# Column vectors from ScalarE's queue, keys first, late projections by halves, and other dummy products in a four-layer kernel

## The diff under test

The column vectors are loaded from ScalarE's queue instead of SyncE's. ScalarE runs a small Identity activation first (`ti`), on a constant that GpSimd sets. The loads and the products of layer 0's keys and queries come ahead of the context's cross keys (f0). The own-row products of value and receptance in layer 3 are made per half of 128 tokens (vx0, vx1, rx0, rx1); value is accumulated in bank C instead of A. The dummies h6 grow from 4 to 6 products, and h7 (4 products) goes. Some steps of each engine change places.

```diff
@@ LOAD_ORDER
-x ct wck cl wk wq wv wcv sm p0 p1 ao qu co r0 cm ...
+x wk ct wq wck wv wcv sm p0 p1 ao qu co r0 cm ...
@@ TENSOR_ORDER
-xt00 xt01 f0 kk0 qq0 vv0 ss0 f1 ...
+xt00 xt01 kk0 qq0 f0 vv0 ss0 f1 ...
...
-wt16 wa15 fo1 wa16 wt17 wy15 wa17 lt1 wy16 wy17 lv1 h6 xt60 xt61 up20 up21 up22 up23 dn20 dn21 dn22 dn23 xt70 h7 xt71 lo vx mx vp kp sp0 dx dc sp1 rt rx rp
-l4 mx4 gx gp ru oo0 os0 me0 oo1 va0 ye0 ye1 yp0 ...
+wt16 wa15 fo1 wa16 wt17 wy15 wa17 wy16 lt1 wy17 lv1 h6 xt60 xt61 up20 up21 up22 dn20 up23 dn21 dn22 dn23 xt70 xt71 vx0 lo vx1 mx vp kp sp0 dx dc sp1
+rt rx0 rx1 rp l4 mx4 gx gp ru oo0 os0 me0 oo1 va0 ye1 ye0 yp0 ...
@@ VECTOR_ORDER
-... wn17 wt17 fo1 la6 ... la71 lb71 he70 he71 sm ...
-... rm001 p4 rk sc100 rm010 rm011 rm100 ow ga sc101 sc110 rm101 sc111 cg0 gd0 ...
+... wn17 fo1 wt17 la6 ... la71 he70 lb71 he71 sm ...
+... rm001 p4 rm010 rk rm011 sc100 ow rm100 sc101 sc110 ga sc111 cg0 rm101 gd0 ...
@@ SCALAR_ORDER
-he00 he01 qe0 ve0 ...
+ti he00 he01 qe0 ve0 ...
-... wo16 lt1 wo17 he60 he61 mw00 ge20 ge21 ge22 ge23 te he70 mw01 he71 lt mw10 p3 ve
-ke dt ls0 ra0 rd00 ra1 rd01 re rd10 l4 ls1 mw11 mw20 rd11 gt ts mw21 gw ao0 sq0 sr0 mw30 ao1 mw31 sq1 he80 sr1 kr0 he81 rr0 kr1 rr1 tt
+... wo16 wo17 mw00 lt1 he60 mw01 he61 ge20 ge21 ge22 mw10 ge23 te he70 mw11 he71 lt
+p3 ve ke dt ra0 ls0 rd00 ra1 rd01 mw20 rd10 re mw21 l4 rd11 mw30 ls1 gt ts ao0 sq0 gw mw31 sr0 ao1 sq1 sr1 he80 tt kr0 he81 rr0 kr1 rr1
@@ POOL_ORDER
-... le15 le16 wb6 le17 lset rb0 rs6 wb7 rs70 rs71 p3 ...
+... le15 wb6 le16 le17 lset rs6 wb7 rs70 rb0 rs71 p3 ...
@@ SyncE
-            def columns():
-                sp.dma_start(cols, dram["cols"]).then_inc(done("constants_loaded"), 16)
@@ ScalarE
+            act.dma_start(cols, dram["cols"]).then_inc(done("constants_loaded"), 16)
             act.dma_start(ident, dram["ident"]).then_inc(done("ident_loaded"), 16)
+            def first_table():
+                act.wait_ge(done("pool_step"), 2)
+                activation(spare, one, ACT.Identity)
...
-                     "ve": copied(A, "vp", "value3", vT3), ...
+                     "ve": copied(C, "vp", "value3", vT3), ...
@@ TensorE
-            def accumulated(bank, weights, source, first, last):
+            def accumulated(bank, weights, source, first, last, of=slice(0, TOKENS)):
                 for k in range(DC):
                     for c in range(DC):
-                        made = matmul(half(bank, c), ...)
+                        made = matmul(half(bank, c)[:, of], ...)
...
+            def projected_half(bank, weights, u, after):
+                def step():
+                    pe.wait_ge(done("l3_square_loaded"), 16 * len(square_weights))
+                    for c in range(DC):
+                        pe.wait_ge(done(f"hT_{c}"), TILES * LAST + u + 1)
+                    pe.wait_ge(done("stream"), after)
+                    accumulated(bank, weights, lambda k: xnT[:, k, PER_TILE * u:PER_TILE * (u + 1), 1:], u == 0, False, slice(u * P, (u + 1) * P))
+                return step
...
             def rates():
                 pe.wait_ge(done("decay"), 1)
+                pe.wait_ge(done("value3"), 1)
...
-                     "vx": projected_own(A, 2, "l3_Wv", None), "vp": projected(A, 2, "l3_Wv"),
+                     "vp": projected(C, 2, "l3_Wv"),
-                     "rx": projected_own(A, 3, "l3_Wr", ("value3", 1)), "rp": projected(A, 3, "l3_Wr"),
+                     "rp": projected(A, 3, "l3_Wr"),
-            steps |= {..., "h6": kept_busy(group[1], 4), "h7": kept_busy(group[3], 4)}
+            steps |= {f"vx{u}": projected_half(C, "l3_Wv", u, TILES * 7 + 1) for u in range(TILES)} | {f"rx{u}": projected_half(A, "l3_Wr", u, TILES * 8) for u in range(TILES)}
+            steps |= {..., "h6": kept_busy(group[1], 6)}
```

More of the change, by code:

```diff
@@ L115 @@
 LOAD_ORDER = """
[L116 to L119, removed]
+x wk ct wq wck wv wcv sm p0 p1 ao qu co r0 cm p2 p3 p4 p5 p6 p7 u0 d0 km p8 p9 p10 p11 p12 p13 p14 p15 K Q V O r1 u1 d1 p16 p17 p18 p19 p20 p21 p22
+p23 p24 p25 p26 p27 p28 p29 p30 p31 wq00 wq01 wq02 wq03 wq04 wq05 wq06 wq07 wo00 wo01 wo02 wo03 wo04 wo05 wo06 wo07 lw wq10 wq11 wq12 wq13 wq14 wq15
+wq16 wq17 wo10 wo11 wo12 wo13 wo14 wo15 wo16 wo17 sq se
 """
 TENSOR_ORDER = """
-xt00 xt01 f0 kk0 qq0 vv0 ss0 f1 f2a f2b f3a f3b f4a f4b f5a f5b f6a tp00 tp01 f6b tp03 tp02 at00 at01 ta00 ta01 yy00 yy01 f7a f7b xt10 xt11 f8a qq1
+xt00 xt01 kk0 qq0 f0 vv0 ss0 f1 f2a f2b f3a f3b f4a f4b f5a f5b f6a tp00 tp01 f6b tp03 tp02 at00 at01 ta00 ta01 yy00 yy01 f7a f7b xt10 xt11 f8a qq1
 f8b ss1 f9a f9b f10a f10b f11a f11b f12a f12b tp10 tp11 f13a f13b tp13 tp12 f14a f14b at10 at11 f15a ta10 f15b ta11 yy10 yy11 f16a f16b f17a xt20 f17b
@@ L129 @@
 f34b wq12 wt10 ws11 wa10 ws12 wq13 wy10 wt11 wq14 wt12 wa11 ws13 ws14 wa12 wq15 wy11 wt13 wq16 wt14 ws15 wa13 wq17 wy12 wa14 ws16 ws17 wt15 wy13 wy14
-wt16 wa15 fo1 wa16 wt17 wy15 wa17 lt1 wy16 wy17 lv1 h6 xt60 xt61 up20 up21 up22 up23 dn20 dn21 dn22 dn23 xt70 h7 xt71 lo vx mx vp kp sp0 dx dc sp1 rt rx rp
-l4 mx4 gx gp ru oo0 os0 me0 oo1 va0 ye0 ye1 yp0 os1 me1 xt80 va1 fk0 yp1 fr0 xt81 fv0 fk1 fr1 fv1
+wt16 wa15 fo1 wa16 wt17 wy15 wa17 wy16 lt1 wy17 lv1 h6 xt60 xt61 up20 up21 up22 dn20 up23 dn21 dn22 dn23 xt70 xt71 vx0 lo vx1 mx vp kp sp0 dx dc sp1
+rt rx0 rx1 rp l4 mx4 gx gp ru oo0 os0 me0 oo1 va0 ye1 ye0 yp0 os1 me1 xt80 va1 fk0 yp1 fr0 xt81 fv0 fk1 fr1 fv1
 """
 VECTOR_ORDER = """
-la0 lb00 lb01 he00 he01 ke0 f0 mk00 mk01 sh00 sh01 pt01 pt03 no00 no01 ae00 ae01 la1 lb10 lb11 he10 he11 mk10 mk11 sh10 sh11 pt11 pt13 no10 no11
-ae10 ae11 la2 lb20 lb21 he20 he21 re3 kb Le f18 Ke Mk0 Sh00 Sh01 Mk1 Sh10 Pt03 Pt01 Sh11 Pt11 no20 Pt13 no21 ae20 ae21 la3 lb30 lb31 he30 he31 la40 lb40
+la0 lb00 lb01 he00 he01 ke0 f0 mk00 mk01 sh00 sh01 pt01 pt03 no00 no01 ae00 ae01 la1 lb10 lb11 he10 he11 mk10 mk11 sh10 sh11 pt11 pt13 no10 no11 ae10
+ae11 la2 lb20 lb21 he20 he21 re3 kb Le f18 Ke Mk0 Sh00 Sh01 Mk1 Sh10 Pt03 Pt01 Sh11 Pt11 no20 Pt13 no21 ae20 ae21 la3 lb30 lb31 he30 he31 la40 lb40
 la41 lb41 he40 he41 wq00 ws00 wq01 fo0 ws01 wn00 wq02 wt00 ws02 wn01 wq03 wn02 wt01 wq04 ws03 wt02 ws04 wq05 wn03 wn04 wt03 wq06 ws05 wt04 ws06 wq07
 wn05 wn06 ws07 wt05 wt06 wn07 wt07 la5 lb50 lb51 he50 he51 wq10 ws10 wq11 wn10 wt10 wq12 ws11 ws12 wq13 wn11 wt11 wn12 wq14 wt12 ws13 ws14 wn13 wq15
-wt13 wn14 wq16 ws15 wt14 wn15 wq17 ws16 wt15 ws17 wn16 wt16 wn17 wt17 fo1 la6 lb60 lb61 he60 he61 la70 lb70 la71 lb71 he70 he71 sm p2 p0 x0 p1 a00 a01
-a02 a03 a10 a11 a12 a13 sc000 sc001 sc010 sc011 rm001 p4 rk sc100 rm010 rm011 rm100 ow ga sc101 sc110 rm101 sc111 cg0 gd0 rm110 rm111 la80 lb80 he80
+wt13 wn14 wq16 ws15 wt14 wn15 wq17 ws16 wt15 ws17 wn16 wt16 wn17 fo1 wt17 la6 lb60 lb61 he60 he61 la70 lb70 la71 he70 lb71 he71 sm p2 p0 x0 p1 a00 a01
+a02 a03 a10 a11 a12 a13 sc000 sc001 sc010 sc011 rm001 p4 rm010 rk rm011 sc100 ow rm100 sc101 sc110 ga sc111 cg0 rm101 gd0 rm110 rm111 la80 lb80 he80
 cg1 gd1 la81 lb81 he81 s21 kr1 out0 out1
@@ L144 @@
 SCALAR_ORDER = """
-he00 he01 qe0 ve0 f1 f2 f3 f4 ex00 ex01 pt00 pt02 f5 f6 ae00 ae01 f7 he10 he11 qe1 f8 f9 f10 f11 ex10 f12 pt10 ex11 f13 pt12 f14 ae10 ae11 f15 f16
+ti he00 he01 qe0 ve0 f1 f2 f3 f4 ex00 ex01 pt00 pt02 f5 f6 ae00 ae01 f7 he10 he11 qe1 f8 f9 f10 f11 ex10 f12 pt10 ex11 f13 pt12 f14 ae10 ae11 f15 f16
 he20 he21 ge00 f17 ge01 ge02 ge03 Le qe2 f19 Ve0 f20 Ve1 Ex00 f21 Ex01 f22 f23 Pt00 Ex10 Pt02 f24 Pt10 Ex11 Pt12 ae20 f25 ae21 f26 f27 he30 he31 ge10
 ge11 ge12 f28 ge13 he40 f29 he41 f30 we00 we01 f31 wo00 we02 wo01 we03 we04 wo02 wo03 we05 we06 wo04 we07 wo05 wo06 wo07 lt0 f32 he50 he51 f33 we10
-wo10 we11 we12 wo11 we13 f34 we14 wo12 we15 wo13 wo14 we16 we17 wo15 wo16 lt1 wo17 he60 he61 mw00 ge20 ge21 ge22 ge23 te he70 mw01 he71 lt mw10 p3 ve
-ke dt ls0 ra0 rd00 ra1 rd01 re rd10 l4 ls1 mw11 mw20 rd11 gt ts mw21 gw ao0 sq0 sr0 mw30 ao1 mw31 sq1 he80 sr1 kr0 he81 rr0 kr1 rr1 tt
+wo10 we11 we12 wo11 we13 f34 we14 wo12 we15 wo13 wo14 we16 we17 wo15 wo16 wo17 mw00 lt1 he60 mw01 he61 ge20 ge21 ge22 mw10 ge23 te he70 mw11 he71 lt
+p3 ve ke dt ra0 ls0 rd00 ra1 rd01 mw20 rd10 re mw21 l4 rd11 mw30 ls1 gt ts ao0 sq0 gw mw31 sr0 ao1 sq1 sr1 he80 tt kr0 he81 rr0 kr1 rr1
 """
@@ L153 @@
 set rs0 mb00 mb01 wb0 lk0 rs1 mb10 mb11 wb1 rs2 cc wb2 wb3 rs3 lk1 wset wb4 vg0 rs40 rs41 wb5 le00 le01 le02 le03 le04 vg1 le05 le06 le07 rs5 le10
-le11 le12 le13 le14 le15 le16 wb6 le17 lset rb0 rs6 wb7 rs70 rs71 p3 rm00 gb rb1 rs80 rs81
+le11 le12 le13 le14 le15 wb6 le16 le17 lset rs6 wb7 rs70 rb0 rs71 p3 rm00 gb rb1 rs80 rs81
 """
@@ L398, in _ @@
                      "u1": ("l1_mlp_w1", "l1_mlp_loaded"), "d1": ("l1_mlp_w2", "l1_mlp_loaded")}
-            steps = {"x": first_stream, "ct": context, "cl": columns, "sm": self_masks, "r0": bias_rows("rows_loaded", 0, 3), "r1": bias_rows("late_rows_loaded", 3, len(ROWS)),
+            steps = {"x": first_stream, "ct": context, "sm": self_masks, "r0": bias_rows("rows_loaded", 0, 3), "r1": bias_rows("late_rows_loaded", 3, len(ROWS)),
```

(33 more changed lines are left out.)

## The computation

```python
x = _L0_xattn_ref(x, ctx_2048, ...)      # layer norm, self attention, cross attention, MLP
x = _L1_xattn_ref(ctx_2048, x, ...)      # keys and values of [context, x], queries of x, RMS norm, MLP
x = _L2_xattn_ref(x, ctx_2048, ctx_2048, ...)   # two cross attentions, 16 heads of 128, MLP
x = _L3_xattn_ref(x, ctx_2048, ..., 0)   # recurrent layer

# L0, first part
ln_out = layernorm(hidden_states, ln1_s, ln1_b)
qkv = ln_out @ w_qkv + b_qkv
...
# L3, first part
xn = _ln(x, ln1_w, ln1_b)
sx = _token_shift(xn, state[:, i1])
xxx = jnp.tanh((xn + sx * maa_x) @ maa_w1).reshape(b, l, 5, 1, EXTRA_MAA)
xxx = jnp.matmul(xxx, maa_w2).reshape(b, l, 5, E)
x5 = xn[:, :, None] + sx[:, :, None] * (maa_stack + xxx)
w = jnp.exp(-jnp.exp(time_decay + jnp.tanh(x5[:, :, 1] @ decay_w1) @ decay_w2))
r = (x5[:, :, 3] @ Wr.T).reshape(b, l, H, S)
k = (x5[:, :, 0] @ Wk.T).reshape(b, l, H, S)
v = (x5[:, :, 2] @ Wv.T).reshape(b, l, H, S)
g = jax.nn.silu(x5[:, :, 4] @ Wg.T)
...      # recurrence over the 64 tokens, group norm, gate, Wo, channel mix
```

## The kernel as it stood

| | |
|---|---|
| time, three executions | 341.51, 343.00 and 319.73 us |
| the profiled execution | 319.32 us; span of its slowest core 317.2 us, of all cores 313.6 to 317.2 us |
| mean granted TensorE clock, cores 0 to 7 | 1.000, 0.995, 1.000, 0.995, 0.995, 1.000, 1.000, 0.995 |
| spans of cores 0 to 7 | 313.6, 315.9, 314.3, 316.0, 315.5, 314.5, 314.8, 317.2 us |
| busy share on the page (PE, PEld, DVE, ACT, POOL) | 92%, 76%, 49%, 39%, 15% |
| the chain that ended last | PE 74%, DVE 9%, issue 5%, SPq 4%, DMA 4% |

### Its profile

The page is one execution under the profiler, slowest core; times in us unless marked ns, Lnnn a source line. Parts: engine busy times, 40 slices in busy tenths (PEclk is TensorE's granted clock), DMA queues, the critical chain, the costliest instruction groups (busy, mean ns, idle before and its releaser), DMA issues.

```text
span 316.0 us, 6710 instructions; the slowest of 8 cores (313.6 to 317.2 us)
## 1 busy us (share of the span) xinstructions
PE 291.7 (92%) x2692; PEld 240.9 (76%) x2692; DVE 154.1 (49%) x365; ACT 124.0 (39%) x364; POOL 47.7 (15%) x92
## 2 busy tenths in 40 slices
PE   1999899999999999999999998999997998998886
PEld 1778668879788987976888786788876986766664
DVE  2466548350269835043555405465424024689854
ACT  0345435345127822814434422234520632355224
POOL 5053017040100004020001000000132000103200
PEclk9999999999999999999999999999999799999999
DMA  7999529980011418919522531450000000000000
GB/s 170 266 209 309 181 64 220 283 268 15 0 35 47 119 37 216 327 44 275 181 71 68 168 101 33 108 160 2 21 2 0 2 0 2 0 0 0 2 1 33
DMA packets 16174, 31.92 MB, mean 101 GB/s; under 512 B 2576, under 2 KB 4112, under 8 KB 15376
## 3 DMA queue, kind: packets, MB, share of 16 engines
q1 hardware_dynamic: 16000, 31.43, 34.9%
q10 hardware_dynamic: 144, 0.07, 0.1%
HBM read 31.23 MB, written 0.26 MB: 100 GB/s over the span
## 4 chain that ended last, share of the span: by engine, by line
PE 74%; DVE 9%; issue 5%; SPq 4%; DMA 4%; POOL 2%; ACT 2%; POOLq 0%; DVEq 0%; ACTq 0%
PE bank L1570 9%; PE bank L1633 9%; PE bank L1437 7%; PE bank L1448 7%; PE bank L1553 7%; PE bank L1555 5%; DMA ring<-in_wk 4%; PE bank L1621 3%; PE bank L1589 3%; PE bank L1717 3%; PE bank L1315 2%; PE bank L1423 2%; PE bank L1301 2%; SPq L314 1%; PE bank L1603 1%
## 5 line engine op out<-in xcount | busy, mean ns | idle before, releaser
L1555 PE MATMUL bank<-ring,ctxT 128*128 128x256 f32 x128 | 31.8, 384 | 3.0 <-ACT kv L708 2.1
L1570 PE MATMUL bank<-hT,first_weights 128*128 128x256 f32 x128 | 31.2, 387 | 0.4 <-DVE front L1103 0.4
L903 DVE TENSOR_TENSOR stream<-bank,with_bias 128x256 f32<-128x256 f32 x16 | 6.6, 423 | 51.0 <-PE bank L1448 36.2
L1553 PE MATMUL bank<-ctxT,ring 128*128 128x256 f32 x128 | 30.5, 384 | 0.8 <-DMA ring<-in_wk 0.8
L1633 PE MATMUL bank<-first_weights,front 128*128 128x256 f32 x128 | 30.1, 381 | 0.0
L1555 PEld LDWEIGHTS bank<-ring,ctxT 128*128 128x128 f32 x128 | 23.2, 190 | 7.3 <-ACT kv L708 3.3
L1553 PEld LDWEIGHTS bank<-ctxT,ring 128*128 128x128 f32 x128 | 23.5, 190 | 4.8 <-issue 1.9
L1570 PEld LDWEIGHTS bank<-hT,first_weights 128*128 128x128 f32 x128 | 23.1, 190 | 4.4 <-issue 1.1
L1633 PEld LDWEIGHTS bank<-first_weights,front 128*128 128x128 f32 x128 | 23.6, 190 | 3.0
L720 ACT ACTIVATE front<-bank,shift 128x65 f32<-128x65 f32 x64 | 19.2, 325 | 13.4 <-DVE shift L1113 13.4
L732 ACT ACTIVATE front<-bank 128x256 f32<-128x256 f32 x32 | 10.6, 386 | 30.9 <-PE bank L1621 30.9
(11 more groups left out here) (241 smaller groups left out, 535.5 us busy)
## 6 DMA issues: line engine op xcount, KB each, us to landing
ring<-in_wk SPq DMA_DIRECT2D x16, 256.0 KB, 9.6
ring<-in_wv SPq DMA_DIRECT2D x16, 256.0 KB, 3.5
first_weights<-in_wq SPq DMA_DIRECT2D x16, 256.0 KB, 5.5
first_weights<-in_wo SPq DMA_DIRECT2D x16, 256.0 KB, 5.7
first_weights<-in_l_w SPq DMA_DIRECT2D x2, 1024.0 KB, 11.8
second_weights<-in_l_mlp_w SPq DMA_DIRECT2D x2, 1024.0 KB, 13.5
second_weights<-in_l_w_fc SPq DMA_DIRECT2D x2, 1024.0 KB, 8.4
rows<-in_rows SPq DMA_DIRECT2D x1, 640.0 KB, 8.6
```

The costliest lines, as they stand in the source:

```text
L1553: last = matmul(half(bank, part), weights[:, k, part * WIDE:(part + 1) * WIDE], in_order(k), start=(k == 0), stop=(k == DC - 1))
L1555: last = matmul(half(bank, part), context[:, k, part * P:(part + 1) * P], weights[:, k, :], start=(k == 0), stop=(k == DC - 1))
L1570: last = matmul(half(Q, e), wq[:, p, k, e * WIDE:(e + 1) * WIDE], h(k), start=(k == 0), stop=(k == DC - 1))
```

## Measured

The kernel needs nearly the same time, 0.46% more.

The changed kernel takes 320.16 us (median of ten executions, 319.63 to 320.51). The ratio to the kernel before is 1.0046, 95% interval 1.0028 to 1.0064, so it is slower by about 1.5 us where 2.1 us less were forecast.

The account below looks back on a forecast made before the run. TensorE was taken to bound the start and most of the middle, VectorE the stretch between 285 and 300 us. The terms, 0.2 + 2.0 + 0.7 - 0.8 = 2.1 us off 319.7, gave 317.6 us, range 314.9 to 321.0.

Parts of the forecast that it names:

- Start: Kernel start: with early column vectors, early table and keys first, TensorE starts at about 8.4 us; gain 0.1 to 0.4 us.
- Six dummies ahead of the last MLP: Pause before the last MLP: about 0.9 us shorter, clock should be kept; 2 us off the slowest core.
- Taking out the other four dummies: Before the transpose at 264.38 us: opens a 2.3 us pause; clock drop one chance in two, up to 1.7 us, mean 0.8.
- Halved value products: Layer 3: half of 1.9 us of value products moves into the earlier eviction gap; mixes start 0.7 us sooner.
- Reordering of the late steps: Later reorderings of VectorE and ScalarE: counted as zero, give or take 1 us.

## Looking back

### Why the prediction was wrong

The forecast was 2.1 us less (317.6 us); the change made the kernel about 1.5 us slower (320.2 us, ratio 1.0046). The main cause is that two real gains were outweighed by three losses, the largest being the dummies taken out between the last two transposes: TensorE then paused 2.26 us, its clock fell on most cores, and with these dummies alone put back the kernel took 318.3 us, 1.9 less. With VectorE's order alone put back it took 319.25 us, with the context keys first again 319.1 us, and with all three 316.9 us, 0.7% under the kernel before.

Point by point:

- **Start, forecast as a gain of 0.1 to 0.4 us: wrong in sign.** The step that failed was that TensorE, with the layer's own keys first, "starts at about 8.4 doing the same work in another order". The comparison value, 8.47 us, was that of the one core whose context weights landed last; the other seven started at 7.40 to 7.92 us. In the kernel before, TensorE went straight from the transposes into the context keys, on six cores 3.5 to 3.6 us after the statistics of x had begun; with the layer's own keys first it must also wait for the eviction, and starts 4.33 us after them on all eight cores. That is 0.8 us, and the trace before already held it. That one core did start earlier, at 8.36 us; the median of the eight went from 7.80 to 8.95 us. In addition x lands later: its statistics start at 4.12 us in the median before and 4.13 in the kernel before with only two more dummies, at 4.62 after, and at 4.36 and 4.48 in the two kernels whose early loads differ from before by the column vectors on ScalarE's queue alone. That queue is therefore the likely cause, but it was not put back by itself. The Trainium skill, "DMA: Bandwidth & Descriptors", section "Issuing engines are not separate DMA queues", says that transfers started by different engines run on the same 16 DMA engines and interleave; by that, an earlier transfer on a second queue can take time from x, and the later start of the statistics agrees. With the context keys first again and the queue left as changed, the cores' spans were 0.5 us shorter in the mean; the rest of that kernel's 1.1 us is not traced.

- **Six dummies ahead of the last MLP, forecast at 2.0 us: right, a little too large.** The clock fell in that pause on four cores of the profile before, and the up products took 9.01 us against 7.38 at full clock, so 1.63 us. The prediction had put them at 6.4 to 7.0 us at full clock, though the cores of the same profile that kept their clock took 7.38. In the kernel before with only this edit no core lost its clock in 11 executions, and the time went down by 0.4%, 1.3 us.

- **Taking out the other four dummies, forecast as one chance in two of up to 1.7 us, so 0.8: the mechanism right, the price wrong.** The fall costs 7.7 minus 6.2 us, so 1.5 us, and it came on 63 of 80 core spans. The metric is the slowest of eight cores, and a loss that each core takes with chance one half is all but certain on one of them; it should have been entered in full. The prediction did not say whether its chance was that of a core or of the whole kernel, and in every one of the ten executions at least five cores lost the clock. Even the gain of the six dummies was a gain of that kind: in 48 executions of the kernel before only 113 of 384 core spans lost the clock, but each execution had one at least. The change took a fall away from 2.4 cores in the mean and gave one to 6.3.

- **Halved value products, forecast at 0.7 us: right.** From the first transpose ahead of layer 3 to its mixes (the second low-rank products) 6.17 us instead of 7.02 wherever the clock held, 0.85 us. The first half fills the 0.75 us for which TensorE had waited for the eviction. The halves were not put back alone, so that all of the 0.85 us is theirs is argued.

- **Reordering of the late steps, forecast as zero, give or take 1: 0.9 us lost, so zero was wrong, within the stated width.** From the fifth mix (the last of layer 3's second low-rank products) to the second statistics of the last norm the changed kernel takes 22.65 us, before 21.74. The profile before showed VectorE busy for 14.76 of 15.0 us between 285 and 300 us, and where an engine has no pauses a new order can remove none and can open some. Two moves cost: the rotation that had filled the wait for the own-weight products went behind it (VectorE idle 0.7 us), and the gate product went behind two scans, so that GpSimd's 1.9 us for the gate offset and the output products came 1.04 us later. With only the gate product back 0.25 us returned; with the whole order back 0.91 us in the trace, 1.2 us in the time.

On a core that loses its clock once in either kernel the trace gives, in microseconds, +0.78 at the dummies ahead of the last MLP, -1.63 in its up products, +0.71 up to the mixes (1.56 lost by the clock, 0.85 gained), and +0.97 behind them, together about +0.8. Against the forecast of -2.1 that is 2.9 more: 1.0 from the start, 0.9 from VectorE's order, 0.7 from the four dummies and 0.4 from the six, less 0.1 from the values. The measured difference is 1.5. Over all executions the cores that lost their clock took 317.35 us in the mean, and 316.24 in the kernel before, so 1.1 us. That the rest comes from the slowest core being drawn from six losing cores instead of two or three is argued, not shown. Why the later start (1.15 us) had shrunk to 0.8 us by the time of the dummies stays open: the delay was still 1.1 us at 21 us, and two kernels with the same steps up to the dummies, the kernel before and that with two more dummies, differ there by 0.3 us themselves (240.19 and 239.87 us).

### What to carry to other kernels

A pause in TensorE's work has to be judged by what follows it, and on the slowest core: a fall of the clock that hits a core with chance one half is to be entered with its full price. Filler moved or shortened at one pause must not open a longer one elsewhere. Read a start or a wait on all cores before comparing with it, since one core can be the exception. In a stretch where an engine never idles, look at each moved step for two things: what it had been hiding, and which other engine's chain begins with it.

### What the runs showed of the hardware

Pauses of 1.6 to 2.3 us were enough to lose the clock, and which core was hit changed from execution to execution. A TensorE pause of 1.57 us between dummies and transposes (and 0.28 us more behind them) cost the clock on 2.4 of 8 cores per execution. One of 2.26 us between two transposes cost it on 6.3 of 8 in the changed kernel; in the three others without those four dummies it was 45 of 88 core spans (context keys first), 58 of 96 (gate product back) and 66 of 96 (VectorE's order back), so 4.1 to 5.5 of 8. With pauses of 0.71 and 0.53 us no core span of 88 lost the clock (the kernel before with six dummies), and 3 of 88 did (the changed kernel with its four dummies back). The clock then went to half, 0.50 in a whole window of 2 us, which is the 1.2 GHz level, although work was waiting; each fall cost 1.5 to 1.6 us.

The Trainium skill, "TensorE: Matmul & The Clock Gate", section "What's actually happening", describes a clock gate that passes half of the pulses in its idle state, and an activity window that runs freely and does not reset when the kernel starts. The trace agrees on the two levels. With a freely running window the same pause would be caught on some cores and missed on others; 113 of 384 and 63 of 80 core spans are consistent with that, but no run here varied it.
